# Expert stage of a fused transformer kernel: the gating product on VectorE instead of GpSimd, and a stage start without the transfer of a bias row

## The diff under test

The product of the last projection with its modulation row goes from GpSimd to VectorE, between two steps of the expert three further on; GpSimd keeps the addition, except for the last expert, where VectorE makes both. GpSimd makes the two additions of an expert in a row, ahead of the token additions. At the start of the stage the bias row is computed on two partitions at once (a matmul with two equal columns, and a multiplier per partition that is 0 or 64), so that no transfer is needed; y is loaded ahead of the weights, the norms come first on VectorE and TensorE, the gates are multiplied into the scale of y instead of into the weights, and the other constants are made after the first y is prepared.

```diff
-            def load_x(e):
+            def load_tokens(e):
+                if e >= 2:
+                    sp.wait_ge(x3_s, 2 * (e - 1))
+                q0, q1, t_ = halves(e)
+                for a, q in enumerate((q0, q1)):
+                    sp.dma_start(x2t[e % 2][:, 2 * a:2 * a + 2, :], d["x2_tok"][q, t_, :].rearrange("(t p) c -> p t c", p=128)
+                                 ).then_inc(x_ld[e % 2], 16)
+            def load_x(e, y_only=False):
                 if e >= 2:
...
                         sp.dma_start(yT[e % 2][:, f, a, :], d["y"][q, f * 128:f * 128 + 128, t_]).then_inc(y_ld[e % 2], 16)
-                if e >= 2:
-                    sp.wait_ge(x3_s, 2 * (e - 1))
-                for a, q in enumerate((q0, q1)):
-                    sp.dma_start(x2t[e % 2][:, 2 * a:2 * a + 2, :], d["x2_tok"][q, t_, :].rearrange("(t p) c -> p t c", p=128)
-                                 ).then_inc(x_ld[e % 2], 16)
+                if not y_only:
+                    load_tokens(e)
...
+            sp.dma_start(gates[:, :], d["gate"].partition_broadcast(128)).then_inc(c_ld[1], 16)
             sp.dma_start(hsel[:, :, :], d["head_of"]).then_inc(c_ld[0], 16)
-            sp.dma_start(gates[:, :], d["gate"].partition_broadcast(128)).then_inc(c_ld[1], 16)
+            sp.dma_start(gcol[:, :], d["gate"].unsqueeze(1)).then_inc(c_ld[3], 16)
+            load_x(0, True)
+            sp.dma_start(wsm[:, :, :, :], d["w_small"].rearrange("a (k p) n -> p a k n", p=128)).then_inc(c_ld[4], 16)
             sp.dma_start(bo[:, :], d["bo"]).then_inc(c_ld[2], 16)
-            sp.dma_start(gcol[:, :], d["gate"].unsqueeze(1)).then_inc(c_ld[3], 16)
-            sp.dma_start(wsm[:, :, :, :], d["w_small"].rearrange("a (k p) n -> p a k n", p=128)).then_inc(c_ld[4], 16)
+            sp.dma_start(rowf[:, 1, :], d["next_b"].partition_broadcast(2)).then_inc(c_ld[7], 16)
             sp.dma_start(vec[:, :, :], d["vec"].rearrange("a p f -> p a f")).then_inc(c_ld[5], 16)
-            sp.dma_start(rowf[:, 1, :], d["next_b"].unsqueeze(0)).then_inc(c_ld[7], 16)
-            load_x(0)
+            load_tokens(0)
             load_rows(0)
...
             sp.dma_start(eb[:, :, :], d["eb"].rearrange("e p f -> p e f")).then_inc(c_ld[6], 16)
-            sp.wait_ge(row_low, 1)
-            sp.dma_start(row2[1:2, :, :], rowl[:, :, :]).then_inc(row_ld, 16)
             load_x(1)
...
                 for q_, q in enumerate((q0, q1)):
-                    sp.wait_ge(x4_s, 2 * m + q_ + 1)
+                    if m == E8 - 1:
+                        sp.wait_ge(x4_last, q_ + 1)
+                    else:
+                        sp.wait_ge(x4_s, 2 * m + q_ + 1)
                     sp.dma_start(d["out"][q, t_, :].rearrange("(t p) c -> p t c", p=128),
...
             nc.gpsimd.memset(power[:, :], -0.5).then_inc(ones_s, 1)
-            pool.wait_ge(ones_s, 3)
+            nc.gpsimd.memset(second_row[:, :], WS).then_inc(ones_s, 1)
+            pool.wait_ge(ones_s, 4)
+            nc.gpsimd.memset(second_row[0:1, :], 0.0).then_inc(ones_s, 1)
...
-            def finish(m, qs):
-                for q in qs:
+            def finish(m):
+                for q in range(2):
                     v = xo[m % 2][:, 2 * q:2 * q + 2, :]
-                    pool.wait_ge(of_s, 2 * m + q + 1)
-                    nc.gpsimd.tensor_tensor(v, v, rows[(m // 2) % 3][:, q, GB, :].unsqueeze(1).to_broadcast([128, 2, C]),
-                                            ALU.mult).then_inc(og_s, 1)
                     pool.wait_ge(og_s, 2 * m + q + 1)
...
                 if m is not None and m >= 1:
-                    finish(m - 1, (0,))
+                    finish(m - 1)
                 if e is not None:
...
                         nc.gpsimd.tensor_tensor(y2l[:, f, :], y2f[:, f, :], y2h[:, f, :], ALU.subtract).then_inc(y2_low, 1)
-                        if e is not None and f == 0:
-                            add_tokens(e, 1)
-                elif e is not None:
+                if e is not None:
                     add_tokens(e, 1)
...
                     root_of(2 * e)
-                if m is not None and m >= 1:
-                    finish(m - 1, (1,))
-                if e is not None:
                     root_of(2 * e + 1)
...
                     prepare(b + 2)
-                if m == E8 - 1:
-                    finish(m, (0, 1))
...
             nc.scalar.activation(keep["norm2"][:, :, :], keep["norm2"][:, :, :], ACT.Sqrt).then_inc(root, 1)
-            act.wait_ge(c_ld[7], 16)
-            act.wait_ge(bob_s, 1)
-            nc.scalar.activation(row2[0:1, :, :], rowf[:, :, :], ACT.Copy, scale=WS).then_inc(row_high, 1)
-            act.wait_ge(c_ld[4], 16)
-            act.wait_ge(c_ld[5], 16)
-            act.wait_ge(gsel, 3)
-            act.wait_ge(bT_mm, 1)
-            for f in range(FT):
-                nc.scalar.activation(wsm[:, 0, f, :], wsm[:, 0, f, :], ACT.Copy, scale=gsc[:, f:f + 1]).then_inc(cw_sc, 1)
-                nc.scalar.activation(wsm[:, 1, f, :], wsm[:, 1, f, :], ACT.Copy, scale=vec[:, 0, f:f + 1]).then_inc(cw_sc, 1)
-            act.wait_ge(cw_sc, 2 * FT)
-            nc.scalar.activation(wsh[:, :, :, :], wsm[:, :, :, :], ACT.Copy, scale=WS).then_inc(cw_high, 1)
+            def constants():
+                act.wait_ge(ones_s, 5)
+                act.wait_ge(c_ld[7], 16)
+                act.wait_ge(bob_s, 1)
+                nc.scalar.activation(rowh[:, :, :], rowf[:, :, :], ACT.Copy, scale=second_row[:, 0:1]).then_inc(row_high, 1)
+                nc.scalar.activation(wsh[:, 2, :, :], wsm[:, 2, :, :], ACT.Copy, scale=WS).then_inc(cw_high, 1)
+                act.wait_ge(vec_s, 1)
+                for f in range(FT):
+                    nc.scalar.activation(wsh[:, 1, f, :], wsm[:, 1, f, :], ACT.Copy, scale=vec_ws[:, f:f + 1]).then_inc(cw_high, 1)
...
                 if e == 0:
-                    act.wait_ge(nsel, 3)
+                    act.wait_ge(nsel, 4)
                 act.wait_ge(y_ld[e % 2], 64 * (e // 2 + 1))
...
                     nc.scalar.activation(v, v, ACT.Copy, scale=rsc[:, f:f + 1]).then_inc(y_sc, 1)
-                if e >= 1:
+                if e == 0:
+                    act.wait_ge(c_ld[4], 16)
+                    nc.scalar.activation(wsh[:, 0, :, :], wsm[:, 0, :, :], ACT.Copy, scale=WS).then_inc(cw_high, 1)
+                else:
...
             prepare(0)
+            constants()
...
+            dve.wait_ge(root, 1)
+            nc.vector.tensor_reduce(nsum[:, :].rearrange("p (g j) -> p g j", j=HG),
+                                    keep["norm2"][:, :, :].rearrange("p (b g) (t j) -> p g j b t", g=NG, j=HG),
+                                    mybir.AxisListType.XY, ALU.add).then_inc(nred, 1)
             dve.wait_ge(c_ld[1], 16)
...
             nc.vector.tensor_scalar(gates[:, :], gates[:, :], 1.0 / H, None, ALU.mult).then_inc(ninv, 1)
-            nc.vector.tensor_scalar(gcol[:, :], gcol[:, :], 1.0 / H, None, ALU.mult).then_inc(gcol_s, 1)
-            dve.wait_ge(bsum, 1)
-            nc.vector.tensor_copy(rowf[:, 0, :], X[0:1, 1, 0:C]).then_inc(bob_s, 1)
+            nc.vector.tensor_scalar(gcol2[:, :], gcol[:, :].to_broadcast([H, 2]), 1.0 / H, None, ALU.mult).then_inc(gcol_s, 1)
             dve.wait_ge(ninv, 3)
...
             nc.vector.tensor_reduce(gsc[:, :], selw[:, 1, :, :], AX, ALU.add).then_inc(gsel, 1)
-            dve.wait_ge(root, 1)
-            nc.vector.tensor_reduce(nsum[:, :].rearrange("p (g j) -> p g j", j=HG),
-                                    keep["norm2"][:, :, :].rearrange("p (b g) (t j) -> p g j b t", g=NG, j=HG),
-                                    mybir.AxisListType.XY, ALU.add).then_inc(nred, 1)
             dve.wait_ge(ntot, 1)
...
             nc.vector.tensor_reduce(rsc[:, :], selw[:, 0, :, :], AX, ALU.add).then_inc(nsel, 1)
+            dve.wait_ge(gsel, 3)
+            dve.wait_ge(nsel, 3)
+            nc.vector.tensor_tensor(rsc[:, :], rsc[:, :], gsc[:, :], ALU.mult).then_inc(nsel, 1)
+            dve.wait_ge(cw_high, 1)
+            nc.vector.scalar_tensor_tensor(out=wsl[:, 0, :, :], in0=wsm[:, 0, :, :], scalar=WS, in1=wsh[:, 0, :, :],
+                                           op0=ALU.mult, op1=ALU.subtract).then_inc(cw_low, 1)
+            dve.wait_ge(bsum, 1)
+            nc.vector.tensor_copy(rowf[:, 0, :], X[0:2, 1, 0:C]).then_inc(bob_s, 1)
+            dve.wait_ge(row_high, 1)
+            nc.vector.scalar_tensor_tensor(out=row2[:, :, :], in0=rowf[:, :, :], scalar=WS, in1=rowh[:, :, :],
+                                           op0=ALU.mult, op1=ALU.subtract).then_inc(row_low, 1)
             dve.wait_ge(c_ld[5], 16)
-            dve.wait_ge(bT_mm, 1)
-            nc.vector.tensor_tensor(bT[:, :], PW[:, 0, 0:FT], vec[:, 2, :], ALU.add).then_inc(bT_s, 1)
-            dve.wait_ge(row_high, 1)
-            nc.vector.scalar_tensor_tensor(out=rowl[:, :, :], in0=rowf[:, :, :], scalar=WS, in1=row2[0:1, :, :],
```

(60 more changed lines are left out.)

## The computation

```python
# second attention: its end
norms = jnp.linalg.norm(out, axis=-1)
denom = jnp.maximum(norms.mean(axis=(0, 2)), 1e-05)
out_norm = out / denom[None, :, None, None]
gate_val = jnp.clip(gate, 0.0, 1.0)
proj = (jnp.einsum('bhtk,hkd->bhtd', out_norm, Wo) + bo[None, :, None, :]) * gate_val[None, :, None, None]
return proj.sum(axis=1) / H
...
# experts
x_attn = _layernorm(x_flat, ln_g, ln_b) @ attn_w + attn_b + x_flat
g = x_attn.reshape(MICRO_BATCHES, E, tpe, Dx)
h = jax.nn.gelu(jnp.einsum('metd,edf->metf', g, w1) + b1[None, :, None, :], approximate=False)
y = jnp.einsum('metf,efd->metd', h, w2) + b2[None, :, None, :]
out = jax.nn.gelu(y @ next_w + next_b, approximate=False)
...
# layer
x = x + ga * _L1_attn_ref(h, ...)
h = _layernorm(x, axis=-1) * (1 + cb) + sb
x = x + gb * _L1_ffn_ref(h, ...)
```

## The kernel as it stood

| What | Value |
|---|---|
| median of three runs | 2069.05 us |
| profiled execution, its time | 2068.8 us |
| its span | 2067.0 us |
| PE busy | 1851.6 us (90%) |
| DVE busy | 1314.4 us (64%) |
| ACT busy | 1180.1 us (57%) |
| POOL busy | 601.1 us (29%) |
| mean granted clock of TensorE | 0.944 |
| expert stage | from 1730.47 us to the end |

### Its profile

The page is one execution under the profiler, slowest core; times in us unless marked ns, Lnnn a source line. Parts: engine busy times, 40 slices in busy tenths (PEclk is TensorE's granted clock), DMA queues, the critical chain, the costliest instruction groups (busy, mean ns, idle before and its releaser), DMA issues. The chain is left out here.

```text
span 2067.0 us, 29571 instructions
## 1 busy us (share of the span) xinstructions
PE 1851.6 (90%) x10317; PEld 752.9 (36%) x10317; DVE 1314.4 (64%) x2607; ACT 1180.1 (57%) x1622; POOL 601.1 (29%) x736
## 2 busy tenths in 40 slices
PE   4789999998879999999999987899999985699998
PEld 3323333322234444444444442233333221354443
DVE  5479888888643553553544524888888771757572
ACT  4268788876742432433323323888888665567663
POOL 5657777662110000000001013111111000354654
PEclk8589999999999999999999996999999996799999
DMA  3344554444260000000000031333433304323310
GB/s 114 62 89 118 133 135 108 121 123 102 95 238 11 11 21 2 21 22 1 22 25 22 21 51 42 52 62 73 72 73 62 62 11 149 113 92 111 124 62 31
DMA packets 119666, 147.92 MB, mean 72 GB/s; under 512 B 19810, under 2 KB 102868, under 8 KB 117460
## 3 DMA queue, kind: packets, MB, share of 16 engines
q1 hardware_dynamic: 119508, 145.79, 27.2%
HBM read 100.34 MB, written 45.14 MB: 70 GB/s over the span
## 5 line engine op out<-in xcount | busy, mean ns | idle before, releaser
L824 DVE TENSOR_REDUCE A_M<-A_SM 128x1 f16<-128x512 f32 x1024 | 657.4, 684 | 154.1 <-PE A_SM L1039 152.0
L590 ACT ACTIVATE A_P<-A_ST 128x1024 f32<-128x1024 f32 x512 | 523.5, 1025 | 146.9 <-PE A_ST L1055 143.8
L1039 PE MATMUL A_SM<-A_KT,A_QS 48*128 48x512 f16 x1024 | 358.7, 405 | 59.6 <-DVE A_M L824 53.4
L1582 PE MATMUL B_PA<-B_Hh,B_wh 128*128 128x512 f16 x1024 | 388.4, 379 | 0.0
L1582 PE MATMUL B_PA<-B_Hl,B_wh 128*128 128x512 f16 x1024 | 388.2, 379 | 0.0
L1501 ACT ACTIVATE B_af<-B_PA,B_sv 128x512 f32<-128x512 f32 x192 | 131.9, 687 | 354.8 <-PE B_PA L1582 354.7
L1055 PE MATMUL A_ST<-A_QS,A_KT 49*128 49x512 f16 x1024 | 304.8, 394 | 7.3 <-DMA A_QS<-A_rows 7.2
L1072 PE MATMUL A_AV<-A_P,A_V 128*32 128x512 f32 x2048 | 283.7, 627 | 4.6 <-ACT A_P L590 4.0
L1039 PEld LDWEIGHTS A_SM<-A_KT,A_QS 48*128 48x128 f16 x1024 | 85.1, 94 | 451.6 <-DVE A_M L824 383.0
L1545 DVE TENSOR_SCALAR B_Hh<-B_af 128x512 f16<-128x512 f32 x128 | 58.4, 456 | 281.4 <-ACT B_af L1501 281.4
L1296 POOL TENSOR_TENSOR B_hl<-B_hf,B_hh 128x512 f16<-128x512 f32 x14 | 16.2, 1156 | 519.2 <-ACT B_hh L1312 519.2
(11 more groups left out here) (346 smaller groups left out, 3191.3 us busy)
## 6 DMA issues: line engine op xcount, KB each, us to landing
D_w_st<-in_we_dram SPq DMA_DIRECT2D x16, 1024.0 KB, 5.0
qk<-A_tr SPq DMA_DIRECT2D x58, 256.0 KB, 2.4
A_KT<-qk SPq DMA_DIRECT2D x96, 128.0 KB, 4.5
A_QS<-qk SPq DMA_DIRECT2D x96, 128.0 KB, 5.0
A_w_st<-in_w_ffn_dram SPq DMA_DIRECT2D x32, 352.0 KB, 3.3
A_QS<-A_rows SPq DMA_DIRECT2D x512, 0.5 KB
w_hi<-A_f_hi SPq DMA_DIRECT2D x32, 176.0 KB, 3.4
w_lo<-A_f_lo SPq DMA_DIRECT2D x32, 176.0 KB, 3.5
```

The source lines that it names most:

```text
L590: nc.scalar.activation(P[:, st, 2 * pair:2 * pair + 2, :], ST[:, u % 2, :, :], ACT.Exp, scale=1.0 / math.sqrt(HD)).then_inc(exp_s, 1)
L824: nc.vector.tensor_reduce(M[G % 2][:, o:o + 1], SM[:, n % 2, :], AX, ALU.max, negate=True).then_inc(max_s, 1)
L1039: nc.tensor.matmul(SM[:, n % 2, :], QS[b % 2][r, 2 * g + pair, tt * 128:tt * 128 + 128], KT[b % 2][r, 2 * g + pair, :], start=True, stop=T ...
L1582: ins = nc.tensor.matmul(out, a, c, start=start and kt == 0 and n_ == 0, stop=stop and kt == kts[-1] and n_ == len(ops) - 1)
```

## Forecast, written ahead of the run

The prediction took the expert stage's chain of waits through GpSimd's token addition, VectorE's layer norms and TensorE as the bound; 6.4 + 4.7 + 1.2 = 12.3 us, from 2069.05 to about 2057 us, between 2053 and 2061.5.

## Measured

The edit hardly moved the run time (-0.45%).

The changed kernel took 2055.18 us, the median of 14 runs (2042.50 to 2067.47); the kernel before, run beside it, took 2064.88 us (2060.17 to 2072.72). The ratio is 0.9955, with a 95% interval of 0.9933 to 0.9977, so the kernel is 9.3 us faster, between 4.7 and 13.8 us.

What follows compares the result with a forecast made beforehand.

Steps and rivals of the forecast that it cites:

- The middle turns: Five middle turns: gating product moved to VectorE takes 2.0 us a turn off the chain, net about 0.95, 4.7 in all.
- Where the products went: Middle turns: the gating product moves to VectorE at a place where VectorE is idle.
- the collision that the prediction had named as a danger: Counter-case: VectorE's products collide with GpSimd's work; with late loads and slow pass about 2073 us; slower by over 0.2%: 0.02.
- What comes back: Middle turns: GpSimd waits for the second product, so the second token addition starts later, 1.05 us lost a turn.
- The start: Stage start: bias row's transfer goes, y loaded and scaled first; first projection some 6.4 us earlier, held by weights' load.
- The end: Kernel end: last product and addition take some 1.35 us on VectorE instead of about 2.6 on GpSimd, 1.2 us less.

## Afterwards

### Why the prediction was right

**What the change did.** It made the kernel 9.3 us faster (ratio 0.9955, 0.9933 to 0.9977). The gain comes from the expert stage, the only code that differs, and in its two profiled traces in two nearly equal parts. The first projection of the stage starts 6.2 us earlier (12.44 us after the stage's first transfer issue instead of 18.63 us), and five middle turns are 1.24 us shorter each (34.56 instead of 35.80 us), 6.2 us in all, because VectorE's second normalising pass (a product with the reciprocal root and a modulation row, four instructions) no longer runs beside two passes of GpSimd: it took 3.66 us before and 1.67 us after. With the new start alone the kernel took 2055.04 us and with the new turns and end alone 2058.99 us, against 2064.70 us before; in their traces the stage was 5.0 and 6.0 us shorter. The prediction was 2057 us, a gain of 12.3 us, with a range of 2053 to 2061.5 us; 2055.18 us was measured. That the time lies so near is in part luck: the forecast started from 2069.05 us, the median of three runs, while the median of 14 is 2064.88 us. From there the same gain would have given 2052.6 us, just below the range, and the measured gain of 9.3 us is three quarters of the forecast one.

**The middle turns.** The step said: GpSimd's gating product overlaps VectorE's second normalising pass, which is 2.0 us slower for it, and moving the product to VectorE takes that off the chain. The amount held in each of the five turns: 3.66 us before and 1.67 us after. But the product was only half of it. Two GpSimd passes lay beside it, the product and the addition behind it, at about 1.0 us each, and the full 2.0 us went because the change moved the addition as well. Two runs show that it is the simultaneous work, not the amount on GpSimd. With all products back on GpSimd but ahead of the token additions, the pass stayed at 1.67 us and the turns fell to 35.15 us; with only the second addition put back beside the pass, the pass rose to 2.65 us and the turns to 34.80 us. The Trainium skill, "SBUF — State Buffer", section "Who interferes with whom", says that a VectorE instruction with two inputs in SBUF, the engines' on-chip memory, contends with a GpSimd instruction that reads SBUF. These traces agree: the pass has two such inputs, and it was slower only beside a GpSimd pass over 128x512 elements. The Trainium skill, same page, section "Summary: rules for kernel authors", says that the second one to issue "fully blocks" until the first finishes. That fits the traces too. Each GpSimd pass stretched one of the four instructions and no other: in one middle turn of the kernel before they took 1.46, 1.48, 0.47 and 0.47 us, and the first began 0.08 us behind the start of a GpSimd pass of 1.26 us and was delayed by 0.99 us, 0.19 us less than what was left of that pass by its record. One measurement goes against the rule as worded: beside GpSimd's reciprocal root, which also reads SBUF but has only 128x4 elements and took 1.18 us, VectorE's first normalising pass, four instructions of the same size, took 1.67 us, as long as the second takes alone.

**Where the products went.** The step took VectorE to be idle where the products go. It was not quite: the first of the two lies beside GpSimd's low pass of g and takes 1.23 instead of 0.68 us, the collision that the prediction had named as a danger. It did not cost the turn anything: VectorE then stood idle for 2.69 us before its next instruction, and the other two terms, 1.99 us less and 0.74 us more, already give 1.25 us, against 1.24 us measured.

**What comes back.** The step said that the later second token addition returns 1.05 us a turn. It returned 0.74 us (it starts 1.52 us after the scaling instead of 0.78 us). The difference of 0.31 us has three parts. The forecast's own terms end at 1920.51 + 2.54 + 2.26 = 1925.31 and so give 0.93 us, not 1.05. GpSimd's passes follow each other closer than their single durations say: the addition and the token addition of 1.27 us start 1.22 us apart, and from the first addition to the second token addition it took 4.68 instead of 4.80 us. And the second scaling itself came 0.07 us later behind the first (4.53 instead of 4.46 us). So the turns gave 6.2 us where 4.7 us were forecast.

**The start.** The step said 6.4 us: the low half of y would come last, at 12.2 us behind the stage's first transfer issue, held by the weights' load. The size held, and so did the hold by the weights: ScalarE waited 1.86 us for the small weights before it made y's high half, and the low half was done 11.8 us after the first issue, at 1731.64 us. But the last thing to come was another. The projection waited until 1732.29 us for the split of the bias row. That small pass started late, since TensorE's product of the biases had waited until 1728.47 us for their load, which the change issues behind y. It then took 1.39 us where it took 0.67 us before, since it lay beside GpSimd's low pass of y, the same collision as in the turns. With only the transfer taken out of the kernel before, the first projection started 16.75 us after the first issue: the transfer had hidden a wait for the low half of y, and only 1.9 us were its own. The forecast did count on this, since it took its gain from the new order of loads and not from the transfer alone. The exact size differs between executions. In the four traces with the new start the projection came 12.44, 12.69, 13.00 and 13.82 us after the first issue, in the two with the old one 18.63 and 19.91 us.

**The end.** The step said: the last product and addition are 1.2 us shorter on VectorE. From the end of the last gelu to the end of the span it took 6.58 us before (2060.42 to 2067.0) and 5.40 us after (2035.40 to 2040.8), 1.2 us less. In two further traces with the old end it took 7.14 and 7.25 us. Not forecast was a loss of 0.3 us in the turn after the middle ones, where TensorE now waits for the low passes of y2, the result of the second product, behind GpSimd's two additions. With one of the two additions put behind these passes, that loss was gone.

**What the sum left out.** The two profiled stages differ by 15.6 us, and 6.2 + 6.2 + 1.2 - 0.3 = 13.3 us of that are the terms above. The rest goes with TensorE's granted clock. The first turn gave 0.9 us (31.32 against 30.46 us; its first twelve matmuls on h2 took 5.30 us before and 4.50 us after). That is not the new start's doing, since in two runs with the old order of the start this turn took 30.84 and 30.15 us. The last projection gave 1.5 us (5.4 us before, where the granted clock fell to 0.50, and 3.95 us after). Whether that part belongs to the change is not shown: it took 5.4 us in all three traces with the old middle turns, and of the four with changed turns 3.95 us in three and 6.9 us in one. The whole-kernel gain of 9.3 us has an interval that reaches from 4.7 to 13.8 us and holds 13.3 us. Much of its width comes from the code ahead of the stage: with the same instructions there, the stage began between 1719.85 and 1730.47 us in the traces. The runs do not say where exactly between 4.7 and 13.8 us the gain lies.

### What to carry to other kernels

When a VectorE instruction with two inputs in SBUF takes longer in one place than in another, look at what GpSimd does at that moment: moving the GpSimd passes to another time was worth 0.65 us a turn without any change of engine, and moving half of its work to VectorE's idle time another 0.59 us. Before removing a wait, look for the next one behind it: taking out the transfer alone gave 1.9 us, and the other 4.3 us came only with the new order of loads, norms and constants. Where the untouched part of a kernel varies by 10 us, read a change of that size from the stage in the traces, against fixed marks.

### What the runs showed of the hardware that was not expected

- What a VectorE instruction loses beside a GpSimd pass is what is left of that pass when it starts, not a fixed price. In the traces of both kernels, instructions with two inputs in SBUF started 0.08, 0.33 and 0.47 us behind a pass of 1.16 to 1.27 us and lost 0.99, 0.70 and 0.55 us, each 0.13 to 0.19 us less than the rest of the pass by its record. Two passes cost the normalising pass 2.0 us, since each caught one instruction at its start. A small VectorE tile is no protection: the split of a row on two partitions grew from 0.67 to 1.39 us beside a pass over 128 partitions.
- VectorE instructions that read one of their two inputs from PSUM, the memory that TensorE writes, were not delayed. The scaling at 1903.46 us (D_X lies in PSUM) took 0.69 us in the middle of GpSimd's low passes of y2, as it does alone.
- Not every GpSimd instruction counts. In the kernel before, its reciprocal root over 128x4 elements lay beside the first normalising pass, which has two inputs in SBUF as well and took 1.67 us:

```profile
1926.96 1.67 DVE L2117 SCALAR_TENSOR_TENSOR D_ht<-D_x,D_mv,D_rows 128x256 f32<-128x256 f32 x4
1927.13 1.18 POOL L1866 TENSOR_TENSOR D_r<-D_ve,D_power 128x4 f32<-128x4 f32 x1 [0.37 <-DVE D_ve L2081]
```

- The same kernel varied by more than one per cent with the granted clock. Of 19 runs of the kernel before, the shortest took 2053.53 us with a mean granted clock of 0.955, the longest 2076.40 us with 0.941, and a straight line through all of them gives 1.1 us for 0.001 of clock.
- The clock did not fall at the same place each time. In the last projection TensorE had stood idle 2.59 us in both kernels before it began. The kernel before began it at full clock and then had a granted clock of 0.72 and 0.50 in the two windows from 0.65 us on, the changed one 1.00 all through. The windows of both, each two microseconds long (PE, PEld, DVE, ACT, POOL busy, then the granted clock):

```profile
2055.00:2057.00 2.00, 2.00 (x13) 0.94 (x11) 0.00 (x0) 0.26 (x1) 1.77 (x2) 0.72 0.03 8
2057.00:2059.00 2.00, 2.00 (x10) 1.05 (x10) 0.00 (x0) 0.34 (x1) 1.51 (x2) 0.50 0.38 131
```

```profile
2030.80:2032.80 2.00, 2.00 (x15) 1.25 (x15) 0.00 (x0) 0.00 (x0) 0.00 (x0) 1.00 0.04 8
2032.80:2034.80 2.00, 1.95 (x15) 1.12 (x14) 1.30 (x2) 0.61 (x2) 0.00 (x0) 1.00 0.00 0
```
